# Attention over an adjacency mask: the last block sums in 256 columns, finishes its row tiles in turn and normalises them straight from PSUM

### Which function is being tuned?

```python
# x: 8192 x 256 float32, adj: 8192 x 8192 int32 (0 or 1), Wq, Wk: 128 x 256
Qn = cos_normalize(x @ Wq.T)
Kn = cos_normalize(x @ Wk.T)
att = softmax(where(adj > 0, Kn @ Qn.T, -9e15), axis=1)
prop = att @ x
has = (adj.sum(axis=1) > 0)[:, None]
prop = has * prop + (1 - has) * x
out = layernorm(x + 0.5 * prop + 0.5 * x)      # per row, over the 256 columns
```

### Which lines change?

In the last block each row tile and slice takes three matmuls of 256 columns, all into the same 256 columns of PSUM. The last three steps are worked on tile by tile: tiles 0 and 1 through all three steps, then tile 2, then tile 3. VectorE reads `acc` from PSUM without a copy; ScalarE multiplies x with its factor; factors are formed for tiles 0 and 1, then 2, then 3, moments and the power for two tiles at a time; each tile is stored on its own, half of it by SyncE, half by ScalarE.

```diff
+        def store_last(eng, t, quads):
+            eng.wait_ge(y_done, TB * (BLOCKS - 1) + t + 1)
+            for q in quads:
+                eng.dma_start(out_tiles[BLOCKS - 1, q][:, D * t:D * (t + 1)], y[LANES * q:LANES * (q + 1), t, :])\
+                   .then_inc(last_stored, 16)
...
 # SyncE
-            sp.wait_ge(y_done, TB * BLOCKS)
-            store_block(BLOCKS - 1)
-            sp.wait_ge(y_free, LOAD * (BLOCKS + 1))
+            for t in range(TB):
+                store_last(sp, t, (0, 1))
+            sp.wait_ge(y_free, LOAD * BLOCKS)
+            sp.wait_ge(last_stored, TB * LOAD)
...
 # GpSimd
-            with_loop(pool, 0, BLOCKS, 1, rows_std)
+            with_loop(pool, 0, BLOCKS - 1, 1, rows_std)
+            for g in range(2):
+                two = slice(2 * g, 2 * g + 2)
+                pool.wait_ge(last_var, g + 1)
+                nc.gpsimd.tensor_tensor(rstd[:, two], var_e[:, two], minus_half[:, two], ALU.pow).then_inc(last_rstd, 1)
...
 # ScalarE
-            copy_acc(BLOCKS - 1)
+            act.wait_ge(x_loaded, LOAD * BLOCKS)
+            act.wait_ge(y_free, LOAD * BLOCKS)
+            for t in range(TB):
+                act.wait_ge(last_x, t + 1)
+                nc.scalar.mul(y[:, t, :], x_row[:, t, :], x_fac[:, t:t + 1]).then_inc(last_x_done, 1)
+            for t in range(TB):
+                store_last(act, t, (2, 3))
...
 # VectorE
-            row_factors(BLOCKS - 1)
-            row_x(BLOCKS - 1)
-            row_prop(BLOCKS - 1)
-            row_stats(BLOCKS - 1)
-            row_moments(BLOCKS - 1)
-            for t in range(TB):
-                row_norm(BLOCKS - 1, t)
+            done = 0
+            def counted(instruction):
+                nonlocal done
+                done += 1
+                return instruction.then_inc(last_fin, 1)
+            def last_factors(t0, t1):
+                ts = slice(t0, t1)
+                dve.wait_ge(last_sums, t1)
+                sums = acc[:, ts, DF]
+                counted(nc.vector.tensor_scalar(half_m[:, ts], sums, 0.0, 0.5, ALU.is_gt, ALU.mult))
+                counted(nc.vector.tensor_scalar(r_max[:, ts], sums, 1e-30, None, ALU.max))
+                dve.wait_ge(last_fin, done)
+                nc.vector.tensor_scalar(x_fac[:, ts], half_m[:, ts], -1.0, 2.0, ALU.mult, ALU.add).then_inc(last_x, t1 - t0)
+                counted(nc.vector.reciprocal(r_inv[:, ts], r_max[:, ts]))
+                dve.wait_ge(last_fin, done)
+                counted(nc.vector.tensor_tensor(r_half[:, ts], r_inv[:, ts], half_m[:, ts], ALU.mult))
+            def last_prop(t):
+                dve.wait_ge(last_fin, done)
+                dve.wait_ge(last_x_done, t + 1)
+                counted(nc.vector.scalar_tensor_tensor(y[:, t, 0:DF], acc[:, t, 0:DF], r_half[:, t:t + 1], y[:, t, 0:DF],
+                                                       ALU.mult, ALU.add))
+            def last_stats(t, prop):
+                dve.wait_ge(last_fin, prop)
+                counted(nc.vector.bn_stats(stats[:, t, :], y[:, t, :]))
+            def last_moments(t0, t1):
+                ...  # row_moments for the tiles t0 to t1 alone; the last one raises last_var
+            def last_norm(t):
+                dve.wait_ge(last_fin, done)
+                dve.wait_ge(last_rstd, t // 2 + 1)
+                nc.vector.tensor_scalar(y[:, t, :], y[:, t, :], mean[:, t:t + 1], rstd[:, t:t + 1],
+                                        ALU.subtract, ALU.mult).then_inc(y_done, 1)
+            last_factors(0, 2)
+            for t in range(2):
+                last_prop(t)
+            for t in range(2):
+                last_stats(t, done)
+            last_moments(0, 2)
+            last_factors(2, 3)
+            last_prop(2)
+            last_stats(2, done)
+            for t in range(2):
+                last_norm(t)
+            last_factors(3, 4)
+            last_prop(3)
+            last_stats(3, done)
+            last_moments(2, 4)
+            for t in range(2, TB):
+                last_norm(t)
...
 # TensorE
+            def joint_tile(t, tile0, slot, first, stop):
+                for u in range(STEP):
+                    x_hi_u = xc[:, bass.ds(tile0 + u, 1), 0:D].rearrange("p a d -> p (a d)")
+                    x_lo_u = xc[:, bass.ds(tile0 + u, 1), D:2 * D].rearrange("p a d -> p (a d)")
+                    cols = slice(u * ROWS + P * t, u * ROWS + P * (t + 1))
+                    nc.tensor.matmul(acc[:, t, 0:D], ph[:, slot, cols], x_hi_u, start=(first and u == 0), stop=False)
+                    nc.tensor.matmul(acc[:, t, 0:D], ph[:, slot, cols], x_lo_u, start=False, stop=False)
+                    last = nc.tensor.matmul(acc[:, t, 0:D], pl[:, slot, cols], x_hi_u, start=False,
+                                            stop=(stop and u == STEP - 1))
+                return last
...
             for n in range(TOTAL - LAG, TOTAL):
-                weighted(n, STEP * (n % STEPS), n % EB, False, n == TOTAL - 1)
+                pe.wait_ge(hi_done, n + 1)
+                pe.wait_ge(lo_done, n + 1)
+                for t in range(2):
+                    last = rest(t, n)                    # joint_tile for step n
+                    if n == TOTAL - 1:
+                        last.then_inc(last_sums, 1)
+            for t in range(2, TB):
+                for n in range(TOTAL - LAG, TOTAL):
+                    last = rest(t, n)
+                last.then_inc(last_sums, 1)
```

More of the change, by code:

```diff
@@ L132, in adjacency_attention @@
         acc_ready, acc_copied = sem("acc_ready"), sem("acc_copied")
+        last_sums, last_fin, last_x, last_x_done = sem("last_sums"), sem("last_fin"), sem("last_x"), sem("last_x_done")
+        last_var, last_rstd, last_stored = sem("last_var"), sem("last_rstd"), sem("last_stored")
         x_loaded, fin, rstd_ready, y_done, y_free = sem("x_loaded"), sem("fin"), sem("rstd_ready"), sem("y_done"), sem("y_free")
@@ new lines, in last_prop @@
+            def last_prop(t):
[7 more added lines that the diff above has]
+            def last_moments(t0, t1):
+                ts = slice(t0, t1)
+                dve.wait_ge(last_fin, done)
+                counted(nc.vector.tensor_tensor(mean[:, ts], stats[:, ts, 1], stats[:, ts, 4], ALU.add))
+                counted(nc.vector.tensor_tensor(diff[:, ts], stats[:, ts, 1], stats[:, ts, 4], ALU.subtract))
+                counted(nc.vector.tensor_tensor(var_sum[:, ts], stats[:, ts, 2], stats[:, ts, 5], ALU.add))
+                dve.wait_ge(last_fin, done)
+                counted(nc.vector.scalar_tensor_tensor(diff_sq[:, ts], diff[:, ts], 0.25, diff[:, ts], ALU.mult, ALU.mult))
+                counted(nc.vector.tensor_scalar(var_mean[:, ts], var_sum[:, ts], 1.0 / D, EPS, ALU.mult, ALU.add))
+                counted(nc.vector.tensor_scalar(mean[:, ts], mean[:, ts], 0.5, None, ALU.mult))
+                dve.wait_ge(last_fin, done)
+                nc.vector.tensor_tensor(var_e[:, ts], var_mean[:, ts], diff_sq[:, ts], ALU.add).then_inc(last_var, 1)
@@ L639, in weighted_0, with weighted_tile, weighted @@
                 last.then_inc(av_done, 1)
-            def weighted(n, tile0, slot, first, last_step, i=None):
+            def weighted_tile(t, tile0, slot, first, stop):
+                for u in range(STEP):
+                    x_both = xc[:, bass.ds(tile0 + u, 1), :].rearrange("p a d -> p (a d)")
+                    x_hi_u = xc[:, bass.ds(tile0 + u, 1), 0:D].rearrange("p a d -> p (a d)")
+                    cols = slice(u * ROWS + P * t, u * ROWS + P * (t + 1))
+                    nc.tensor.matmul(acc[:, t, :], ph[:, slot, cols], x_both, start=(first and u == 0), stop=False)
+                    last = nc.tensor.matmul(acc[:, t, 0:D], pl[:, slot, cols], x_hi_u, start=False,
+                                            stop=(stop and u == STEP - 1))
+                return last
+            def joint_tile(t, tile0, slot, first, stop):
+                for u in range(STEP):
+                    x_hi_u = xc[:, bass.ds(tile0 + u, 1), 0:D].rearrange("p a d -> p (a d)")
+                    x_lo_u = xc[:, bass.ds(tile0 + u, 1), D:2 * D].rearrange("p a d -> p (a d)")
+                    cols = slice(u * ROWS + P * t, u * ROWS + P * (t + 1))
+                    nc.tensor.matmul(acc[:, t, 0:D], ph[:, slot, cols], x_hi_u, start=(first and u == 0), stop=False)
+                    nc.tensor.matmul(acc[:, t, 0:D], ph[:, slot, cols], x_lo_u, start=False, stop=False)
+                    last = nc.tensor.matmul(acc[:, t, 0:D], pl[:, slot, cols], x_hi_u, start=False,
+                                            stop=(stop and u == STEP - 1))
+                return last
+            def weighted(n, tile0, slot, first, last_step, i=None, joint=False):
                 pe.wait_ge(hi_done, n + 1)
@@ L651, in weighted @@
                             pe.wait_ge(acc_copied, TB * (i - 1) + t + 1)
[L652 to L658, removed]
```

(14 more changed lines are left out.)

### What does the profiler show before the change?

One profiled execution on the slowest core, in us unless ns is written; L12 is line 12 of the kernel. 1 busy time (PEld: TensorE's weight loads), 2 busy tenths in 40 slices (PEclk: granted clock), 3 DMA queues, 4 the chain that ended last, 5 costly groups with the idle time before them and its releaser, 6 DMA issues.

```text
span 2110.0 us, 36505 instructions
## 1 busy us (share of the span) xinstructions
PE 2076.5 (98%) x11904; PEld 1191.1 (56%) x11904; DVE 1549.7 (73%) x1903; ACT 1579.6 (75%) x1727; POOL 131.8 (6%) x122
## 2 busy tenths in 40 slices
PE   6999999999999999999999999999999999999997
PEld 4777655555555555555555555555555555555554
DVE  5777777768676786867768686776867777686765
ACT  5777777777777777777777777777777777777774
POOL 3454100000000000000000000000000000000000
PEclk9999999999999999999999999999999999999999
DMA  9777777767677685776867668677676777776770
GB/s 207 191 187 184 155 155 141 153 140 147 142 144 153 132 171 120 145 158 131 169 123 166 138 127 169 127 161 142 145 145 132 157 140 150 142 148 141 144 146 10
DMA packets 286867, 310.09 MB, mean 147 GB/s; under 512 B 12016, under 2 KB 275184, under 8 KB 286832
## 3 DMA queue, kind: packets, MB, share of 16 engines
q1 hardware_dynamic: 286832, 309.64, 70.4%
HBM read 297.53 MB, written 12.06 MB: 147 GB/s over the span
## 4 chain that ended last, share of the span: by engine, by line
issue 90%; PE 7%; DMA 1%; DVE 1%; SPq 0%; POOL 0%; ACT 0%; POOLq 0%; DVEq 0%
PE acc L590 2%; PE acc L637 1%; PE acc L635 1%; PE acc L633 1%; DMA xt<-x_t 1%; DMA raw<-adj 1%; PE acc L604 0%; PE sc L619 0%; PE sc L618 0%; PE sc L617 0%; SPq L169 0%; DVE ex L442 0%; POOL rn L268 0%; DVE pl L448 0%; ACT packed L323 0%
## 5 line engine op out<-in xcount | busy, mean ns | idle before, releaser
L656 PE MATMUL acc<-xc,ph 128*128 (+1 forms) x3840 | 1273.8, 379 | 0.0
L657 PE MATMUL acc<-xc,pl 128*128 (+1 forms) x3840 | 1046.7, 273 | 0.0
L442 DVE SCALAR_TENSOR_TENSOR ex<-mask,ex 128x1024 f32<-128x1024 int8 x512 | 628.7, 1228 | 496.5 <-ACT ex L335 494.3
L335 ACT ACTIVATE ex<-sc 128x1024 f32<-128x1024 f32 x512 | 525.1, 1026 | 450.3 <-PE sc L619 449.6
L656 PEld LDWEIGHTS acc<-xc,ph 128*128 128x128 f16 x3840 | 375.7, 98 | 453.6 <-ACT acc_s L352 2.1
L448 DVE TENSOR_TENSOR pl<-ex,ph 128x1024 f16<-128x1024 f32 x512 | 623.6, 1218 | 0.0
L323 ACT ACTIVATE packed<-raw 128x1024 int8<-128x1024 int32 x512 | 542.0, 1059 | 5.2 <-DVE mask L433 5.2
L330 ACT CAST ph<-ex 128x1024 f16<-128x1024 f32 x512 | 531.8, 1039 | 6.8 <-DVE ex L442 6.8
L657 PEld LDWEIGHTS acc<-xc,pl 128*128 128x128 f16 x3840 | 375.8, 98 | 93.9
L617 PE MATMUL sc<-kk,qh 128*128 (+1 forms) x1024 | 388.4, 379 | 2.9 <-DVE kk L427 2.9
L619 PE MATMUL sc<-kk,ql 128*128 (+1 forms) x1024 | 388.6, 379 | 0.0
(11 more groups left out here) (62 smaller groups left out, 527.3 us busy)
## 6 DMA issues: line engine op xcount, KB each, us to landing
raw<-adj SPq DMA_DIRECT2D x512, 512.0 KB, 8.1
x_row<-x SPq DMA_DIRECT2D x96, 128.0 KB, 8.7
out<-y SPq DMA_DIRECT2D x64, 128.0 KB, 8.7
xt<-x_t SPq DMA_DIRECT2D x15, 512.0 KB, 10.9
y<-x SPq DMA_DIRECT2D x32, 128.0 KB, 2.7
k_split<-acc_s SPq DMA_DIRECT2D x14, 256.0 KB, 8.0
kk<-k_split SPq DMA_DIRECT2D x14, 256.0 KB, 8.7
xt<-x_t SPq DMA_DIRECT2D x2, 256.0 KB, 4.4
```

The lines of the kernel that those rows point to most:

```text
L335: nc.scalar.activation(ex[:, s % EB, :], sc[:, (s + 1) % 2].rearrange("p a n -> p (a n)"), ACT.Exp, scale=1.0 / SCALE ** 2).then_inc(exp_d ...
L442: nc.vector.scalar_tensor_tensor(both, mask[:, half, :, STEP * pair:STEP * (pair + 1)].rearrange("p n a -> p a n"), 0.0, both, ALU.is_gt, ...
L656: nc.tensor.matmul(acc[:, t, :], ph[:, slot, cols], x_both, start=(first and u == 0), stop=False)
L657: last = nc.tensor.matmul(acc[:, t, 0:D], pl[:, slot, cols], x_hi_u, start=False, stop=(last_step and u == STEP - 1))
```

### How fast was the old version?

| what | value |
|---|---|
| time, median of 3 runs | 2113.49 us (2111.49 to 2113.52) |
| the profiled execution: its time, its span | 2111.78 us, 2110.0 us |
| granted clock of TensorE, mean | 0.995 |
| TensorE busy | 2076.5 us (98%) |
| VectorE busy, ScalarE busy | 1549.7 us (73%), 1579.6 us (75%) |
| TensorE busy from 1970.00 to 2080.00 | 110.00 of 110.00 us |
| the last two `pl` of VectorE | from 2087.95 for 2.48 us |
| last block, on VectorE: x times factor, propagation, statistics (L480, L486, L492), four each | 350, 480, 412 ns each |
| last block: from the first moment to the start of the power | 2102.72 to 2103.66 |
| last block: the power on GpSimd | 1.01 us |
| the four stores at the end | 128 KB each, 2.1 us from issue to landing |

### What happened to the run time?

Run time stayed within half a per cent, down by 0.15%.

| | before | with the change |
|---|---|---|
| time, median of 20 runs | 2112.94 us (2110.68 to 2114.97) | 2109.7 us (2107.41 to 2111.65) |
| ratio, 95% interval | | 0.9985 (0.9979 to 0.9991) |
| the profiled execution: its time, its span | 2111.78, 2110.0 us | 2111.11, 2109.3 us |

The kernel became 3.2 us faster, 0.15%; the interval allows 1.9 to 4.4 us. Runs of one kernel spread over more than 4 us, so that the two profiled executions cannot be set beside each other by their spans alone. They are cut into three parts here. The cuts are the first score matmul of the last block and the start of the last matmul of all; the first is read from the timeline of TensorE, of before and then with the change, step 0 and step 31 of the last block.

What follows compares the result with a forecast made beforehand. The prediction took TensorE, busy for 98% of the span, to bound the kernel; -2.9 (tail), -0.7 (stores) and +0.9 (pace) gave -2.7 us, so 2110.8 us, range 2107.8 to 2113.4.

Steps and rivals of the forecast that it cites:

- VectorE, not TensorE, sets the end: Kernel's end: with the change, VectorE's work on the last block finishes 7.1 us behind TensorE and decides when the kernel ends.
- VectorE's chain: Last block, from tile 1 to the last normalisation: 7.2 us plus 3.8 us, 11.0 us; 7.1 behind TensorE instead of 10.0.
- 3.9 us of head start: Last block: tiles 0 and 1 are finished about 3.9 us (12 triples) before TensorE ends.
- The stores: After the last normalisation: stores of half the bytes on two queues should save about 0.7 us.
- TensorE's pace: Last block: three matmuls of 256 columns replace a pair of 512 and 256, adding about 0.9 us over 32 steps.
- 24 triples: First block's matmuls of 256 columns, read as taking 2.62 us, against 2.59 us for the pairs of a step.
- strongest way to be slower: Rolled loop: a triple costs 20 ns more than a pair, 256 add 5 us, time 2115 us; slower given 0.05.
- The sum: Whole kernel: -2.9 - 0.7 + 0.9 = -2.7 us, giving 2110.8 us, or 0.13% less.
- the tail's gain: Behind TensorE's last matmul: VectorE ends 7.1 us behind instead of 10.0, entered as -2.9 us.

### Why was the prediction right?

The kernel became 3.2 us faster because the tail, from the start of TensorE's last matmul to the end of the span, shrank from 14.16 to 10.81 us; the three smaller matmuls gave 0.64 us of that back. Two things shortened the tail: VectorE's own path lost three steps, and VectorE begins on tiles 0 and 1 while TensorE still works on tiles 2 and 3. With all four tiles normalised at once, so that the path is short but VectorE starts only behind the last matmul, its last normalisation ended 8.37 us behind that matmul's start, against 10.25 before and 7.52 with the change; the tail was 12.96 us, for the stores then came in a burst, and the time ratio to before 0.9996 (0.9987 to 1.0005). With TensorE's last three steps put back into the old order, and nothing else, so that the tiles are taken in turn nearly without a head start, the last normalisation ended 10.13 us behind, the tail was 13.4 us and the kernel took 2112.82 us against 2112.83 before (ratio 0.9999, 0.999 to 1.0008). So taking the tiles in turn pays only with the head start: without it VectorE ends later than with all tiles at once. The head start with the longer path was not run. By an estimate it gains little: with 3.0 us of steps put back (rows below) for the 1.07 us that VectorE now waits for ScalarE, the last normalisation would end some 9.5 us behind, 0.8 us sooner than before.

Point by point:

- **VectorE, not TensorE, sets the end.** Forecast, and shown: with 2.6 us of TensorE's work on tiles 2 and 3 left out, the span still ended 14.74 us after tile 1's last matmul, as with the change.
- **VectorE's chain.** The forecast summed 11.0 us from tile 1 to the last normalisation, 7.1 us behind TensorE instead of 10.0. Measured from the ends that the trace models for matmuls (start plus 0.27 us): 2094.83 to 2106.01 is 11.2 us, and 2098.76 to 2106.01 is 7.25 us, against 10.0 before. The 3.9 us of head start were read right as well (3.93). The chain's sum is nearer than its terms: the durations that the forecast names (factors 0.75 three times, moments 0.9 twice, propagation and statistics 0.95 four times, the power 1.0, normalisations 1.4) make 10.25 us, and 0.75 us have no name. In the trace the waits for ScalarE's multiplication, for which it names no price, took 1.07 us (0.31 and twice 0.38), and the power, on two columns instead of four, 0.70 us.
- **The head start is largely spent again.** VectorE's end moved by only 2.73 us, though it starts 3.9 us ahead of TensorE's end and lost from its path the copy (of which 0.65 us lay behind TensorE's end), the addition (1.22 us) and the multiplications (1.14 us). These are their rows in the timeline of before:

```profile
2094.20 2.54 ACT L352 COPY acc_s<-acc 128x512 f32<-128x512 f32 x4 [5.03 <-PE acc L657]
...
2097.40 1.22 DVE L467 TENSOR_TENSOR acc_s<-acc_s 128x1020 f32<-128x1020 f32 x1
2098.65 1.14 DVE L480 TENSOR_SCALAR y<-x_row,x_fac 128x256 f32<-128x256 f32 x4
```

  By the rows with the change, the second and third factors (1.3 us), the second moments (0.8 us) and the waits for ScalarE's multiplication (1.1 us) take most of the rest. Of the 2.73 us, 1.88 are there with all tiles done at once (10.25 to 8.37); the turn with its head start adds only 0.85 (8.37 to 7.52).
- **The stores.** The forecast gave 0.7 us to half the bytes on two queues. With the old stores put back alone, the part behind the last normalisation grew from 3.29 to 3.94 us: 0.65 us. But the reason was incomplete: the same split stores took 4.59 us when all four tiles became ready at once, for each queue needs about 0.45 us to issue one transfer and has eight; the four stores of before took 3.91 us. The split gains because tiles 0 and 1 are issued some 4 us ahead of tiles 2 and 3. The Trainium skill, page "Trainium Kernel Development and Optimization", section "Key Constraints", says that transfers from several issuing engines share the same 16 DMA engines and that more issuers save issue time only. On the issue time the traces agree: with all tiles ready at once the two queues issued for 3.63 and 3.71 us, where a transfer landed in 1.6 to 1.8 us (medians). That the queues share the engines no run here tests.
- **TensorE's pace.** Three matmuls of 256 columns for one of 512 and one of 256 were forecast to add 0.9 us over the last block: 0.03 us per step, from 2.59 us for the pairs of a step and 2.62 us for what it calls 24 triples. Those are 24 matmuls, which make the eight triples of one step, so that the sum stands. They added 0.64 us (132.33 to 132.97 us from the block's first score to the last matmul; 132.97 or 132.98 also in three kernels with the same matmuls). That is 0.02 us per step; the two readings, to a hundredth of a us, could not tell it from 0.03. It is 2.5 ns for each of the 256 triples, not the 20 ns that the forecast named as its strongest way to be slower. The Trainium skill, page "VectorE: DVE Perf Modes", section "The TRN2 errata — SBUF-src ops pay a fixed extra latency per instruction", gives a matmul of FD columns 6 + FD cycles of 2.4 GHz, and at least 60; one matmul more per triple would then be 6 cycles, 2.5 ns (an estimate from that page), and the trace agrees.
- **The sum.** Forecast -2.9 - 0.7 + 0.9 = -2.7 us; the traces give -2.73 - 0.62 + 0.64 = -2.71 us. That the two agree so closely is luck: the tail's gain was put 0.25 us too large and the cost of the triples 0.26 us too large, and these cancel. The mechanism and the size of each term were right within 0.3 us. The medians differ by 3.24 us, and 2.7 lies within what their interval allows (1.9 to 4.4). Whether the last half microsecond is real is open: runs of one kernel differ by 4 us. The traces suggest that this lies in the start: six of them, one of each kernel, reach the last block within 4.05 us of one another, while the part from there to the last matmul agrees within 0.01 us where the matmuls are the same.

### What carries over to other kernels?

A tail is worth cutting from both sides: let the producer finish some tiles early, and shorten the consumer's chain. Here the short chain without the head start ended 1.88 us nearer to TensorE than before if done once, and 0.12 us if done tile by tile; the head start with the long chain was not tried. Before splitting a chain by tiles, count its short operations again for each part: a head start of 3.9 us brought VectorE's end forward by only 0.85 us against the same chain done once. And where small stores end a kernel, count the issues on each queue (here about 0.45 us each, and 4.59 us from the last result to the end when eight came at once on each queue) rather than the bytes alone.

### What did the runs show of the hardware?

- At the kernel's end, issuing transfers of 32 partitions one after another took 0.43 to 0.46 us each, whether they moved 128 KB (1.73 us for four) or 32 KB (3.63 us for eight on SyncE, 3.71 on ScalarE, with all tiles ready at once). In the earlier blocks an issue of 128 KB lasted 0.32 us (median of 60). The median landing was 2.1 us for 128 KB and 1.6 or 1.7 us for 32 KB, as the DMA view shows for the end of before, and then with the change:

```profile
out<-y SPq DMA_DIRECT2D x4, 128.0 KB, 2.1
```

```profile
out<-y SPq DMA_DIRECT2D x8, 32.0 KB, 1.6
out<-y ACTq DMA_DIRECT2D x8, 32.0 KB, 1.7
```

- VectorE's propagation took 0.48 us from PSUM, as from SBUF before (480 ns): reading the 255 columns in place did not lengthen the instruction. Four of them took 2.04 us from PSUM with all tiles done at once and 1.66 us before; the new code makes each wait for the one before and the old did not, and no run separates that wait from the place read.
- GpSimd's power took 0.70 us for two columns and 1.01 us for four, so that doing it twice on two columns costs GpSimd 0.4 us more than once on four.
